# A selective scan's sum turned back on TensorE, its last unit added directly, and two diagonals made by GpSimd

## What was changed

The sum of a sample's first seven units is still taken by transposes, and without u * D. ScalarE copies this sum to SBUF (`yT`), and TensorE turns it back onto a bank that already holds u * D (`skip`), and adds the last unit there with the identity as weights. The gated product is then made channels by rows, so the turn and the two copies behind the gate are gone. To match, the res rows are made channels by rows. The diagonals of units 1 and 2 of sample 0 are written by GpSimd in one instruction of 128 x 512 each. Three idle products ahead of `norm/1` are gone, x is added to the attention's product and x2 to the last one by transposes instead of products with the identity, and the orders of all engines are new, those of the attention too (not shown). Ways "S" and the step `decays` exist in the code and are used by no step. The core of the diff:

```diff
 IDLE = {"x": (10, 0), "xn": (1, 0), "pool": (1, 0), "K": (0, 0), "N": (0, 0), "Y0": (0, 0), "square": (0,) * 2 * NITER,
-        "cube": (0,) * 2 * NITER, "proj": (0, 0), "norm": (0, 3), "conv": (0, 0),
+        "cube": (0,) * 2 * NITER, "proj": (0, 0), "norm": (0, 0), "conv": (0, 0),
...
-PE_UNITS = ((1, 2, 3, 4, 5, 6), (1, 2, 3, 4, 5, 6))
+DRIVEN = ('DGGAAAAD', 'DAAAAAAD')
+MERGED = 8
...
-        bc/0 norm/1 conv/1 x2T/1 b.0/0 duT/0 res/1 b.7/0 delta/1 bc/1 drive.1/0 b.0/1 sum.0/0 drive.2/0 duT/1
+        bc/0 norm/1 conv/1 x2T/1 b.0/0 duT/0 res/1 b.7/0 delta/1 bc/1 drive.1/0 duT/1 sum.0/0 b.0/1 drive.2/0
         sum.1/0 drive.1/1 b.7/1 drive.3/0 sum.0/1 drive.2/1 drive.4/0 sum.1/1 drive.3/1 sum.2/0 drive.5/0
-        drive.4/1 sum.3/0 drive.6/0 sum.2/1 sum.4/0 drive.5/1 sum.3/1 sum.5/0 sum.4/1 drive.6/1 sum.5/1 sum.6/0
-        sum.7/0 turn_y.0/0 turn_y.1/0 sum.6/1 out/0 sum.7/1 g/0 turn_y.0/1 turn_y.1/1 out/1 g/1
+        drive.4/1 sum.3/0 drive.6/0 sum.2/1 drive.5/1 sum.4/0 sum.5/0 sum.3/1 sum.4/1 drive.6/1 sum.6/0 skip/0
+        sum.5/1 turn_y/0 sum.7/0 skip/1 sum.6/1 out/0 turn_y/1 sum.7/1 g/0 out/1 g/1
...
-        v_gate/0 res/0 proj/1 res_gate/0 delta/0 stats/1 soft/0 bc/0 norm/1 decay.0/0 decay.1/0 conv/1 diag.1/0
-        v_gate/1 res/1 diag.2/0 x2T/1 res_gate/1 delta/1 duT/0 bc/1 soft/1 diag.1/1 diag.3/0 decay.0/1 diag.2/1
-        decay.2/0 duT/1 decay.1/1 decay.3/0 diag.4/0 decay.2/1 decay.4/0 decay.3/1 diag.3/1 diag.5/0 diag.4/1
-        decay.5/0 diag.6/0 decay.4/1 decay.6/0 diag.5/1 decay.5/1 diag.6/1 decay.7/0 decay.6/1 decay.7/1
-        turn_y.0/0 turn_y.1/0 out/0 turn_y.0/1 turn_y.1/1 out/1
...
+        v_gate/0 res/0 proj/1 res_gate/0 delta/0 stats/1 soft/0 bc/0 norm/1 decay.0/0 decay.1/0 x2T/1 conv/1
+        v_gate/1 diag.3/0 diag.4/0 res/1 delta/1 res_gate/1 duT/0 bc/1 soft/1 decay.2/0 decay.0/1 duT/1 diag.1/1
+        decay.1/1 decay.3/0 diag.2/1 decay.2/1 diag.3/1 decay.3/1 diag.5/0 decay.4/0 decay.5/0 diag.4/1
+        decay.6/0 diag.6/0 decay.4/1 decay.5/1 diag.5/1 decay.7/0 decay.6/1 diag.6/1 yT/0 decay.7/1 yT/1 out/0
+        out/1
...
-        G.4/0 G.5/0 G.4/1 pickers/0 G.5/1 ffn1/0 scan.0/0 ffn1/1 scan.1/0 scan.0/1 scan.2/0 scan.1/1 scan.3/0
...
+        G.4/0 G.5/0 G.4/1 pickers/0 G.5/1 ffn1/0 diag.1/0 ffn1/1 diag.2/0 scan.0/0 scan.1/0 scan.0/1 scan.2/0
...
-        cut_res/0 ffn1/1 stats/1 sres/0 delta/0 norm/1 soft/0 conv/1 bc/0 cut_v/1 drive.0/0 u/1 cut_res/1
-        scan.0/0 sres/1 delta/1 bc/1 soft/1 scan.1/0 drive.0/1 scan.0/1 scan.2/0 scan.1/1 scan.3/0 scan.2/1
-        scan.4/0 scan.3/1 scan.5/0 scan.4/1 scan.6/0 drive.7/0 scan.5/1 scan.7/0 scan.6/1 drive.7/1 gated/0
-        scan.7/1 hc.7/1 out/0 gated/1 ffn2/0 out/1 ffn2/1
+        cut_res/0 ffn1/1 stats/1 sres/0 delta/0 norm/1 soft/0 conv/1 bc/0 cut_v/1 drive.0/0 u/1 scan.0/0
+        cut_res/1 sres/1 delta/1 bc/1 soft/1 scan.1/0 drive.0/1 scan.0/1 scan.2/0 scan.1/1 scan.3/0 scan.2/1
+        scan.4/0 scan.3/1 scan.5/0 scan.4/1 scan.6/0 drive.7/0 scan.5/1 scan.7/0 scan.6/1 drive.7/1 scan.7/1
+        gated/0 hc.7/1 out/0 gated/1 ffn2/0 out/1 ffn2/1
     """,
...
+        yT_part = [a.rearrange("p (t d) -> p t d", t=TT) for a in part(TT * DI)]
...
             def read_c(b, k):
@@ -572,7 +587,7 @@
                     pe.wait_ge(I["folds_sb"], 4)
                 keep_busy(bank(b, 3), IDLE["proj"][b])
                 for t in range(TT):
-                    pe.matmul(bank(b, 2)[:, t * C:(t + 1) * C], xT[b][:, t * P:(t + 1) * P], ident,
...
                 pe.wait_ge(S["x2_ready"], b + 1)
-                for t in range(TT):
-                    mm = pe.matmul(bank(b, 3)[:, t * DI:(t + 1) * DI],
-                                   xpT[b][:, KC - 1 + t * P:KC - 1 + (t + 1) * P], win[:, DI:2 * DI],
-                                   start=True, stop=True)
+                for d in range(DT):
+                    mm = pe.matmul(bank(b, 3)[:, d * T:(d + 1) * T], win[:, DI + d * P:DI + (d + 1) * P],
+                                   xpT[b][:, KC - 1:KC - 1 + T], start=True, stop=True)
                 mm.then_inc(S["res_ps"], 1)
 
...
             def drive(b, k):
-                pe.wait_ge(E["diag_ready"][b], among(PE_UNITS[b], k) + 1)
+                way = DRIVEN[b][k]
+                if way == "G":
+                    pe.wait_ge(E["gdiag_ready"][b], among(b, "G", k) + 1)
+                else:
+                    pe.wait_ge(E["diag_ready"][b], among(b, "AS", k) + 1)
                 pe.wait_ge(S["duT_ready"], b + 1)
                 if k == 0:
                     pe.wait_ge(S["sres_ready"], b + 1)
                 else:
                     pe.wait_ge(E["h_ready"][b], k)
+                slot = among(b, way, k) % 2
...
             def sum_states(b, k):
 
...
                     pe.wait_ge(S["duT_ready"], b + 1)
                 for d in range(DT):
                     for n in range(NQ):
-                        if k not in POOL_UNITS[b]:
-                            pe.wait_ge(E["last_hc"][b], NQ * d + n + 1)
-                        mm = sum_rows(b, k, d, n, k == 0 and d == 0 and n == 0,
-                                      k == NU - 1 and d == DT - 1 and n == NQ - 1)
-                if k == 0:
-
+                        if k == NU - 1:
+                            if k not in POOL_UNITS[b]:
+                                pe.wait_ge(E["last_hc"][b], NQ * d + n + 1)
+                            mm = pe.matmul(bank(b, 1)[:, d * T:(d + 1) * T], ident, hc[b][:, k % 2, d, n, :],
+                                           start=False, stop=(d == DT - 1 and n == NQ - 1))
+                            continue
+                        for t in range(TT):
+                            mm = pe.matmul(bank(b, 0)[:, t * DI + d * P:t * DI + (d + 1) * P],
+                                           hc[b][:, k % 2, d, n, t * P:(t + 1) * P], ident, is_transpose=True,
+                                           start=(k == 0 and d == 0 and n == 0 and t == 0),
+                                           stop=(k == NU - 2 and d == DT - 1 and n == NQ - 1 and t == TT - 1))
+                mm.then_inc(E["sum_ps"][b], 1)
...
+            def skip_u(b, _):
+
+                last = [j for j in range(NU) if DRIVEN[b][j] == "D"]
+                if last:
+                    pe.wait_ge(E["dBu_ready"][b], last[-1] + 1)
+                else:
+                    pe.wait_ge(S["bc_hi"], 2 * b + 2)
+                pe.wait_ge(I["wconv_ready"], 1)
+                for d in range(DT):
+                    pe.matmul(bank(b, 1)[:, d * T:(d + 1) * T], ddiag[:, d, :], u[b][:, d, :],
+                              start=(d == 0), stop=False)
+
+            def turn_y(b, _):
+
+                pe.wait_ge(S["yT_part_ready"], b + 1)
+                for t in range(TT):
+                    for d in range(DT):
+                        pe.matmul(bank(b, 1)[:, d * T + t * P:d * T + (t + 1) * P],
+                                  yT_part[b][:, t, d * P:(d + 1) * P], ident, is_transpose=True,
+                                  start=False, stop=False)
+
+            def project_out(b, _):
+                pe.wait_ge(S["yT_part_ready"], b + 1)
+                for t in range(TT):
+                    pe.matmul(bank(b, 0)[:, t * C:(t + 1) * C], x2T[b][:, t * P:(t + 1) * P], ident, is_transpose=True,
+                              start=(t == 0), stop=False)
+                for d in range(DT):
+                    pe.wait_ge(S["ym_ready"], DT * b + d + 1)
...
                     for t in range(TT):
-                        for d in range(DT):
-                            mm = pe.matmul(bank(b, 0)[:, t * DI + d * P:t * DI + (d + 1) * P],
-                                           u[b][:, d, t * P:(t + 1) * P], ddiag[:, d, :], start=False, stop=False)
-                mm.then_inc(E["sum_ps"][b], 1)
-
-            def turn_y(b, t):
-
-                pe.wait_ge(S["ymT_ready"], TT * b + t + 1)
-                for d in range(DT):
-                    mm = pe.transpose(bank(b, 3 - t)[:, d * P:(d + 1) * P],
-                                      ymT[b][:, t, d * P:(d + 1) * P], ident)
-                mm.then_inc(S["ymT_ps"], 1)
-
-            def project_out(b, _):
-                for t in range(TT):
-                    pe.matmul(bank(b, 1)[:, t * C:(t + 1) * C], x2T[b][:, t * P:(t + 1) * P], ident,
-                              start=(t == 0), stop=False)
-                for t in range(TT):
-                    pe.wait_ge(S["ym_ready"], TT * b + t + 1)
-                    for d in range(DT):
-                        mm = pe.matmul(bank(b, 1)[:, t * C:(t + 1) * C], ym[b][:, d, t * P:(t + 1) * P], wout[:, d, :],
...
-            def y_out(b, t):
-
-                act.wait_ge(S["ymT_ps"], TT * b + t + 1)
-                copy(ym[b][:, :, t * P:(t + 1) * P],
-                     bank(b, 3 - t)[:, 0:DI].rearrange("p (d t) -> p d t", t=P)).then_inc(S["ym_ready"], 1)
...
+            def yT_out(b, _):
+
+                act.wait_ge(E["sum_ps"][b], NU - 1)
```

(153 more changed lines are left out.)

42 lines of the change are left out of this document (19 added, 23 removed).

## What the kernel has to compute

```python
x = x + attention(layernorm(x), W_attn, W_proj)   # 16 heads, 64 landmarks, 6 inverse iterations
x = x + ffn(layernorm(x), w_re, w_im, bias)
x = x + mamba(layernorm(x), ...)
x = x + ffn(layernorm(x), w_re, w_im, bias)

# mamba, for a sample of 256 rows: d = 256 channels, n = 16 states
u = silu(conv(v) + conv_b);  v, res = split(x @ W_in)
delta, Bm, Cm = split(u @ W_x);  delta = softplus(delta @ W_dt + b_dt)
state = exp(delta * A) * state + delta * Bm * u   # [d, n], step by step over the rows
y = sum over n of state * Cm, + u * D
mamba = (y * silu(res)) @ W_out
```

## Baseline

| | before |
|---|---|
| time, median of 3 runs | 151.65 us (151.48 to 152.65) |
| the profiled execution: its time, its span | 151.84 us, 148.5 us (cores 147.8 to 148.7) |
| busy, share of the span: PE, DVE, ACT, POOL | 91%, 82%, 62%, 42% |
| scan of one unit (DVE), x16 | 2277 ns each |
| one unit times C (POOL), x15 | 2362 ns each |
| one 128x128 block of a diagonal (ACT), x48, 4 to a unit | 391 ns each |
| granted clock of PE, in tenths | 9 in every slice |

### One profiled run, no edit

How to read it: one execution, slowest core, us unless ns; L and a number is a source line. 1 busy time by engine, 2 the same in 40 slices (tenths; PEclk the granted TensorE clock), 3 DMA queues, 4 the chain that set the end, 5 groups by cost and what they waited for, 6 DMA issues and landing times.

```text
span 148.5 us, 3951 instructions; the slowest of 8 cores (147.8 to 148.7 us)
## 1 busy us (share of the span) xinstructions
PE 135.4 (91%) x1601; PEld 110.7 (75%) x1601; DVE 121.2 (82%) x213; ACT 92.1 (62%) x231; POOL 61.6 (42%) x57
## 2 busy tenths in 40 slices
PE   6899999999999999999998857966999999987991
PEld 2497876889979798778777545855798889975890
DVE  1659999477479984798878898999996999999973
ACT  3345894156225177055477999799999999941021
POOL 8000562027472470810000000606798899998000
PEclk9999999999999999999999999999999999999999
DMA  5784600000000000000000061026824652100011
GB/s 99 152 227 102 105 11 0 4 2 4 4 4 0 4 4 0 4 4 0 4 0 0 4 166 48 2 69 117 229 50 111 169 105 72 12 0 0 0 35 35
DMA packets 8049, 7.29 MB, mean 49 GB/s; under 512 B 2496, under 2 KB 5728, under 8 KB 8032
## 3 DMA queue, kind: packets, MB, share of 16 engines
q1 hardware_dynamic: 7888, 6.99, 20.5%
q10 hardware_dynamic: 144, 0.07, 0.3%
HBM read 6.76 MB, written 0.29 MB: 47 GB/s over the span
## 4 chain that ended last, share of the span: by engine, by line
PE 65%; DVE 13%; POOL 9%; ACT 7%; issue 4%; DVEq 0%; POOLq 0%
PE PS L505 18%; POOL arena L1075 9%; PE PS L661 8%; PE PS L683 5%; PE PS L397 3%; DVE arena L1352 3%; PE PS L542 3%; PE PS L458 3%; PE PS L468 3%; PE PS L548 3%; PE PS L390 2%; ACT arena L961 2%; DVE spe L1268 2%; PE PS L487 1%; PE PS L627 1%
## 5 line engine op out<-in xcount | busy, mean ns | idle before, releaser
L1075 POOL TENSOR_TENSOR arena<-arena,c_ring 128x1024 f32<-128x1024 f32 x15 | 35.2, 2362 | 32.5 <-DVE arena L1352 30.7
L1352 DVE TENSOR_TENSOR_SCAN arena<-arena,PS 128x1024 f32<-128x1024 f32 x16 | 35.9, 2277 | 1.6 <-PE PS L661 1.5
L505 PEld LDWEIGHTS PS<-work 64*64 64x64 f32 x832 | 27.2, 133 | 4.7 <-issue 4.0
L505 PE MATMUL PS<-work 64*64 64x72 f32 x832 | 29.1, 224 | 0.1
L961 ACT ACTIVATE arena<-delta,negA 128x255 f32<-128x255 f32 x64 | 26.4, 498 | 0.0
L1060 POOL TENSOR_TENSOR work<-work 128x576 f32<-128x576 f32 (+1 forms) x12 | 14.7, 1228 | 25.9 <-DVE work L1185 23.5
L661 PE MATMUL PS<-arena 128*128 128x256 f32 x96 | 22.9, 385 | 1.6 <-DVE arena L1352 1.6
L661 PEld LDWEIGHTS PS<-arena 128*128 128x128 f32 x96 | 17.3, 190 | 4.6 <-issue 2.5
L683 PE MATMUL PS<-tb,arena 128*128 128x128 f32 x128 | 16.6, 276 | 0.7 <-POOL arena L1075 0.7
L797 ACT ACTIVATE work<-work 128x576 f32<-128x576 f32 (+1 forms) x12 | 7.2, 609 | 15.4 <-DVE work L1193 13.5
L683 PEld LDWEIGHTS PS<-tb,arena 128*128 128x128 f32 x128 | 14.2, 140 | 2.8 <-POOL arena L1075 1.7
(11 more groups left out here) (185 smaller groups left out, 234.9 us busy)
## 6 DMA issues: line engine op xcount, KB each, us to landing
c_ring<-c_dram SPq DMA_DIRECT2D x16, 256.0 KB, 5.9
df<-in_dft SPq DMA_DIRECT2D x1, 320.0 KB, 4.2
xin<-in_L_attn_a_x SPq DMA_DIRECT2D x2, 128.0 KB, 2.5
win<-in_L_attn_b_W_in SPq DMA_DIRECT2D x1, 256.0 KB, 6.5
convw_b<-in_L_attn_b_conv_w SPq DMA_DIRECT2D x1, 256.0 KB, 7.0
xT<-in_xT SPq DMA_DIRECT2D x2, 128.0 KB, 4.1
out_x<-m_xn SPq DMA_DIRECT2D x2, 128.0 KB, 1.9
wqkv<-in_L_attn_a_W_attn SPq DMA_DIRECT2D x1, 192.0 KB, 4.5
```

What stands on the lines that cost most here:

```text
L505: mm = pe.matmul(pairs(b)[h, q, c0:ZC], lhs[b][h, q, 0:NL], rhs[b][h, q, c0:ZC], start=True, stop=True)
L1075: pool.tensor_tensor(hc[b][:, k % 2].rearrange("p d n t -> p d (n t)"), hst[b][:, k % 2].rearrange("p d n t -> p d (n t)"), c_ring[b][:, k ...
L1352: dve.tensor_tensor_scan(flat(hst[b][:, k % 2]), flat(dA[b][:, k % 2]), flat(driven(b)), 0.0, ALU.mult, ALU.add).then_inc(E["h_ready"][b], 1)
```

## Timing with the edit

Change in run time: +2.2%.

The changed kernel is slower: 155.55 us median of 4 runs (154.24 to 156.53), against 151.56 (151.12 to 152.65) for the kernel before, a ratio of 1.0223 (95% interval 1.0131 to 1.0315). In some executions of any of these kernels half of the chip shows a lower clock and the time is some per cent longer; the ratios in this document leave such executions out, while the medians and ranges hold them, but for one of 158.98 us of the changed kernel.

The account below looks back on a forecast made before the run. Bound by several engines: ScalarE and VectorE from 99 to 118 us, GpSimd and VectorE to 135, PE's short products at the end. Sum -0.8 - 0.4 - 0.3 + 0.4 = -1.1 us: 150.5 from 151.65 us, range 148.7 to 152.4.

Parts of the forecast that it names:

- the new orders in the attention: Start and attention: PE is full there, so the orders alone were said to bring nothing that could be counted.
- The rival that the prediction named: Sample 1's gate cut beside GpSimd's first multiplication: 1.8 us more, tail 0.8 worse, 153.1 us; slower by over 1% 0.14.
- Scan stretch: From 99 to 135 us: two of sample 0's diagonals leave ScalarE for GpSimd, 3.1 us at most, counted as 0.8 us faster.
- Second sample's exponentials: Before the scan stretch: sample 1's exponential chain no longer stands behind a diagonal, estimated 0.4 us faster.
- Turning x by transposes: Start and attention: saves half of 0.61 us, 0.3 us for one of two such places on the path.
- Tail: At the end: gated product's turn goes, but last unit's products cost more and the turn back precedes them; plus 0.4 us net.

## Review

### Why the prediction was wrong

The main cause of the slower time is the new order in which SyncE issues the 16 reads of C from memory. A read that had to wait for its slot in the ring stood ahead of reads that could have gone at once and were needed sooner, so GpSimd, which has no idle time to give there, waited for C up to three times, 1.81, 1.71 and 2.67 us on the slowest core. With the old order of reads alone put back, the changed kernel took 151.37 us instead of 155.55 (ratio to before 0.9974 against 1.0223), and with the new order alone put into the kernel before, that one took 157.77 us (ratio 1.0348).

The step that failed: the sum held no term for the transfers. The prediction counted nothing for the new orders in the attention, and for the scan it took GpSimd as bound by its own multiplications, 16.67 of 17 us, without a word on the order of C's reads. With so little idle time a late read of C lands on the end: core 3 waited 5.3 us more than core 1 did in the same stretch and ended 6.0 us later. The changed lines of SyncE's order were part of the change; what the sum lacked is the comparison of when each slot comes free, what stands ahead of each read, and when its unit is multiplied. The rival that the prediction named, VectorE's cut of a gate beside GpSimd's multiplication, did not come about: the cut ran in 0.40 us, as it began right behind the scan, and delta's cut took 0.42 us, where it had taken 2.21 before.

The second missed step, a smaller one: the three idle products ahead of the second sample's turn were not in the sum either. Without them PE fell to the lower clock from 84 to 88 us on four of eight cores, and the convolution's eight parts took 3.19 us instead of 1.89. With none of the late reads left, these products are worth about 1 us (151.37 us without, 150.30 with; the longest span is 149.4 and 148.4 us on average). While the reads are late they are worth nothing that was measured (155.17 against 155.55).

The rest of the forecast came out close in its total, by luck. With reads and idle products as before, all other parts of the change gave 150.30 us against 151.72, ratio 0.9916 (0.9890 to 0.9941), about 1.3 us faster; forecast were 1.1. But the longest span of the eight cores fell by only 0.35 us (148.8 to 148.4 on average over these executions), and the mean span of all cores by 0.5. The remaining 0.95 us lie in the part of the time that is outside the longest span: 2.4 to 3.2 us in all 20 executions of the kernel before whose spans were taken, 1.7 to 2.1 in all but one of the 35 of the changed kernel and of the experiments, the kernel before with only the new reads among them. That part belongs to no term of the forecast, and its cause is open. Term by term, from the traces of a core of the changed kernel with neither the dip nor a long wait (span 147.7 us) and the slowest core of before (148.7 us), counted from the product that turns x in the second attention output (74.72 and 74.90 us):

- Scan stretch, forecast -0.8 because two diagonals leave ScalarE: the scans wait 0.32 us instead of 1.21 for the drive of unit 2 of sample 1, -0.89. The size is right, the reason is not. PE works without a gap ahead of this drive in both kernels, so no diagonal holds it up. What went is the eight products of u * D, which stood right before it; the change moved them to the end (`skip`). PE before, then after:

```profile
108.95 1.04 PE L683 MATMUL PS<-tb,arena 128*128 128x128 f32 x8
109.83 1.06 PE L704 MATMUL PS<-ddiag,u 128*128 128x128 f32 x8
110.72 3.62 PE L661 MATMUL PS<-arena 128*128 128x256 f32 x16
```

```profile
108.49 1.04 PE L720 MATMUL PS<-tb,arena 128*128 128x128 f32 x8
109.36 3.73 PE L686 MATMUL PS<-arena 128*128 128x256 f32 x16
```

  From the start of the sum to the start of the drive it is 0.87 us instead of 1.77, 0.90 less, which is the whole gain. ScalarE has no more room than before either: 18.98 of 19 us busy on core 3, against 18.94. That the forecast named this size was luck.
- Second sample's exponentials, forecast -0.4: the first scan starts 0.63 us sooner, but VectorE then waits 1.78 us for the gate from ScalarE, and the second scan starts only 0.28 sooner, -0.28.
- Turning x by transposes, forecast -0.3: the product takes 0.38 us instead of 0.61, and delta's product behind it starts no sooner (3.82 us after the mark in both). It was off the path: 0.
- Tail, forecast +0.4: from the last drive to the last statistics it takes 10.03 us instead of 9.51, +0.52. The last unit's products take 1.89 us where eight transposes had taken 1.44, and the turn back (0.60 us) stands ahead of them. Right.

Together the traces give -0.65 us, from one core of each kernel.

### What to carry to other kernels

A queue that is issued in order has its own critical path: a transfer that waits for a buffer must stand behind every transfer that is ready and needed sooner. For each transfer set side by side when its slot comes free, what stands ahead of it and when its data is used; where the user has next to no idle time, as GpSimd here with 16.67 of 17 us, a late microsecond is close to a microsecond of the kernel. And what leaves one engine is not always what frees the path: look at what stands directly ahead of the step that is waited for. And when eight cores run one program, read the spread of their spans first: a wide spread asks what some cores wait for, not what all of them do.

### What was not expected of the hardware

- The same read of 256 KB took from 3.0 to 10.4 us from issue to landing in the changed kernel, median 4.3 to 6.4 us by core, in one execution. The harm of a read issued too late goes with that: the same order gave three waits on core 3 (median 5.7 us), one of 1.25 us on core 5 (4.4) and none on core 1 (4.4). What sets the landing on each core was not tried.
- The clock's dip from 84 to 88 us came on four cores of eight and not on the others, with the same gaps of 0.79 and 0.56 us in PE's work on core 7, which had it, and on core 5, which had not. With three short products in the first gap it came on none of the 48 core traces of the six profiles that have them.
- With GpSimd late, PE's clock can fall behind it: in the kernel before with the new reads it was 0.72 to 0.77 from 136 to 142 us on five of eight cores, which cost about 1 us each. On core 5 PE had been idle from 134 to 136 us. In the changed kernel, with the same waits on core 3, the clock there stayed at 1.00; what decides it was not tried.
